# Sorted experts: first product with standing weights from a ScalarE copy, no turns of the gated rows

### What does this kernel compute?

```python
def _L1_ffn_ref(x, scale, centroids, up_w, down_w):
    skip = x
    xn = _rms_norm(x, scale)
    ids = jnp.argmin(_dist2(xn, centroids), axis=-1)
    out = jnp.zeros_like(x)
    for e in range(N_EXPERTS):
        h = jnp.einsum('bsd,dh->bsh', xn, up_w[e])
        a, g = jnp.split(h, 2, axis=-1)
        y = jnp.einsum('bsh,hd->bsd', a * jax.nn.silu(g), down_w[e])
        out = jnp.where((ids == e)[..., None], y, out)
    return out + skip
```

### Which lines change?

The first product is made turned: ScalarE copies the tile's expert from `up` into `wt` (two buffers, two halves), two tiles ahead, the copies of 128 x 128 pieces of it are the weights, and `xT` (128 columns) moves. The result has the hidden values on partitions, so the gated `u` is used by the second product as it is. The turns into `pz` and the copy to `uT` are gone. The wait for the experts' load (`u_in`) moves from TensorE to ScalarE.

```diff
-    uT, ysb = sb("uT4", [P, 2, FC, P]), sb("ysb", [P, YR, D])
+    wt, ysb = sb("wt", [P, 2, 2, DC, F1]), sb("ysb", [P, YR, D])
...
-        def half(j, h, e, sig):
+        def half(j, h, sig):
+            pe.wait_ge(w_up, 2 * j + 2 - h)
             pe.wait_ge(t_up, DC * NG + j + 1)
             if j >= 2:
                 pe.wait_ge(gated, j - 1)
-            for c in range(DC):
-                m = pe.matmul(ph[:, j % 2, h, :], xT[:, j % 2, c, :], up[:, e, c, h * F1:(h + 1) * F1],
-                              start=(c == 0), stop=(c == DC - 1))
+            for f in range(FC):
+                for c in range(DC):
+                    m = pe.matmul(ph[:, j % 2, h, f * P:(f + 1) * P], wt[:, j % 2, h, c, f * P:(f + 1) * P],
+                                  xT[:, j % 2, c, :], start=(c == 0), stop=(c == DC - 1))
             m.then_inc(sig, 1)
-
-        def turn_u(j):
...
-                m = pe.transpose(pz[:, f * P:(f + 1) * P], u[:, j % 2, f * P:(f + 1) * P], ident[:, :])
-            m.then_inc(z_pe, 1)
 
         def second(j, e):
...
-            pe.wait_ge(z_up, j + 1)
+            pe.wait_ge(gated, j + 1)
...
-                m = pe.matmul(py[:, 0:D], uT[:, j % 2, f, :], down[:, e, f, :], start=(f == 0), stop=(f == FC - 1))
+                m = pe.matmul(py[:, 0:D], u[:, j % 2, f * P:(f + 1) * P], down[:, e, f, :], start=(f == 0), stop=(f == FC - 1))
...
         turn_x(0)
-        pe.wait_ge(u_in, 16 * E1)
...
-            half(j, 1, now, up_g)
-            turn_u(j - 1)
-            half(j, 0, now, up_a)
+            half(j, 1, up_g)
+            half(j, 0, up_a)
             turn_x(j + 1)
             second(j - 1, last)
...
+        def weights(j):
+            if not is_tile(j):
+                return
+            e = act.value_load(texp_i[0:1, j:j + 1], min_val=0, max_val=E1 - 1)
+            for h, used in ((1, up_g), (0, up_a)):
+                if j >= 2:
+                    act.wait_ge(used, j - 1)
+                act.activation(wt[:, j % 2, h], up[:, e, :, h * F1:(h + 1) * F1], ACT.Copy).then_inc(w_up, 1)
...
-        def turned_u(j):
...
-            act.activation(uT[:, j % 2].rearrange("p f s -> p (f s)"), pz[:, :], ACT.Copy).then_inc(z_up, 1)
...
+        act.wait_ge(chosen, 2)
+        act.wait_ge(u_in, 16 * E1)
+        weights(0)
+        weights(1)
         for j in range(MT):
             tanh(j)
-            turned_u(j - 1)
-        turned_u(MT - 1)
+            weights(j + 2)
...
         def gate(j):
...
-                dve.wait_ge(z_pe, j - 1)
+                dve.wait_ge(y_pe, j - 1)
```

More of the change, by code:

```diff
@@ L2193, in phase_4 @@
     y_out = [sem(f"y_out{q}") for q in range(YR)]
-    res_up, up_a, up_g, thd, half_up, gated, z_pe, z_up, y_pe, y_up = (
-        sem(n) for n in ("res_up", "up_a", "up_g", "thd", "half_up", "gated", "z_pe", "z_up", "y_pe", "y_up"))
+    res_up, up_a, up_g, thd, half_up, gated, w_up, y_pe, y_up = (
+        sem(n) for n in ("res_up", "up_a", "up_g", "thd", "half_up", "gated", "w_up", "y_pe", "y_up"))
     block = ctx.enter_context(nc.Block())
@@ L2251, in half, with second @@
                 pe.wait_ge(gated, j - 1)
-            for c in range(DC):
-                m = pe.matmul(ph[:, j % 2, h, :], xT[:, j % 2, c, :], up[:, e, c, h * F1:(h + 1) * F1],
-                              start=(c == 0), stop=(c == DC - 1))
+            for f in range(FC):
+                for c in range(DC):
+                    m = pe.matmul(ph[:, j % 2, h, f * P:(f + 1) * P], wt[:, j % 2, h, c, f * P:(f + 1) * P],
+                                  xT[:, j % 2, c, :], start=(c == 0), stop=(c == DC - 1))
             m.then_inc(sig, 1)
-        def turn_u(j):
+        def second(j, e):
             if not is_tile(j):
@@ L2261, in turn_u @@
             if j:
-                pe.wait_ge(z_up, j)
-            for f in range(FC):
-                m = pe.transpose(pz[:, f * P:(f + 1) * P], u[:, j % 2, f * P:(f + 1) * P], ident[:, :])
-            m.then_inc(z_pe, 1)
-        def second(j, e):
-            if not is_tile(j):
-                return
-            pe.wait_ge(z_up, j + 1)
-            if j:
                 pe.wait_ge(y_up, j)
             for f in range(FC):
-                m = pe.matmul(py[:, 0:D], uT[:, j % 2, f, :], down[:, e, f, :], start=(f == 0), stop=(f == FC - 1))
+                m = pe.matmul(py[:, 0:D], u[:, j % 2, f * P:(f + 1) * P], down[:, e, f, :], start=(f == 0), stop=(f == FC - 1))
             m.then_inc(y_pe, 1)
@@ L2321, in _ @@
             last = now
-        turn_u(MT - 1)
         second(MT - 1, last)
```

### What did one profiled run look like?

One profiled execution on the slowest core, in us unless ns is written; L12 is line 12 of the kernel. 1 busy time (PEld: TensorE's weight loads), 2 busy tenths in 40 slices (PEclk: granted clock), 3 DMA queues, 4 the chain that ended last, 5 costly groups with the idle time before them and its releaser, 6 DMA issues. The chain is left out here.

```text
span 996.9 us, 22868 instructions
## 1 busy us (share of the span) xinstructions
PE 928.6 (93%) x7535; PEld 785.5 (79%) x7535; DVE 737.1 (74%) x2237; ACT 519.0 (52%) x1498; POOL 466.1 (47%) x641
## 2 busy tenths in 40 slices
PE   3999999999999999987999999999999996499997
PEld 3788888888888787986898899998899983266664
DVE  3789999999998675876677777887777767545552
ACT  1888888888888677754333444333444324011111
POOL 8677776777675477763122212122312221344432
PEclk9999999999999899997999999999999995599999
DMA  9301001000100112227100003400000007311110
GB/s 266 106 24 33 19 20 30 27 19 20 35 5 3 36 60 70 82 69 239 59 1 1 1 26 99 125 8 13 20 1 1 1 1 290 117 36 41 38 36 7
DMA packets 39541, 51.90 MB, mean 52 GB/s; under 512 B 6028, under 2 KB 35489, under 8 KB 39427
## 3 DMA queue, kind: packets, MB, share of 16 engines
q1 hardware_dynamic: 37410, 45.82, 14.8%
q0 software_dynamic: 2016, 4.64, 1.7%
HBM read 46.74 MB, written 4.62 MB: 52 GB/s over the span
## 5 line engine op out<-in xcount | busy, mean ns | idle before, releaser
L626 ACT ACTIVATE cx<-cT,nmax 112x375 f32<-112x375 f32 x256 | 153.3, 601 | 10.8 <-DVE nmax L822 8.5
L814 DVE CUSTOM_DVE_ANT_0 cT<-ps,maskf 112x375 f32<-112x375 f32 x256 | 128.1, 542 | 7.9 <-PE ps L341 7.2
L2071 POOL TENSOR_TENSOR tr<-hT,wihT 128x448 f32<-128x448 f32 x24 | 27.8, 1158 | 213.6 <-ACT wihT L1749 213.6
L354 PE MATMUL pt<-ident,cx 112*125 112x112 f32 x768 | 122.8, 283 | 3.3 <-DVE eT L830 1.7
L354 PEld LDWEIGHTS pt<-ident,cx 112*125 112x125 f32 x768 | 100.9, 188 | 26.4 <-issue 17.6
L1722 ACT ACTIVATE e<-pc,nb,kr 125x112 f32<-125x112 f32 x144 | 62.2, 442 | 52.5 <-DVE nb L1838 52.5
L2253 PE MATMUL e_ph<-e_up,e_xT 128*128 x168 | 80.8, 606 | 1.7 <-DVE e_xT L2475 1.7
L2351 ACT ACTIVATE e_th<-e_ph 128x512 f32<-128x512 f32 x21 | 12.6, 598 | 112.7 <-PE e_ph L2253 112.7
L940 DVE SCALAR_TENSOR_TENSOR x_ext<-ps,gates,x_ext 112x256 f32<-112x256 f32 x128 | 52.8, 477 | 24.6 <-PE ps L516 24.4
L1591 PEld LDWEIGHTS pc<-qT,cT 128*125 128x125 f32 x576 | 68.2, 189 | 3.3 <-ACT e L1722 1.2
L1602 PE MATMUL pu<-cx,e 125*112 125x257 f32 x288 | 70.4, 381 | 0.0
(11 more groups left out here) (354 smaller groups left out, 2744.4 us busy)
## 6 DMA issues: line engine op xcount, KB each, us to landing
e_up<-in_up_dram SPq DMA_DIRECT2D x8, 1024.0 KB, 14.2
ctxT<-in_ctxT_dram SPq DMA_DIRECT2D x16, 375.0 KB, 3.0
cx<-in_ctx_dram SPq DMA_DIRECT2D x48, 125.0 KB
cT<-in_ctxT_dram SPq DMA_DIRECT2D x16, 375.0 KB
rows<-in_ctx_dram SPq DMA_DIRECT2D x12, 375.0 KB
down<-in_down_dram SPq DMA_DIRECT2D x8, 512.0 KB, 7.2
down<-in_w_dram SPq DMA_DIRECT2D x2, 1024.0 KB, 11.6
x_rows<-x_ext SPq DMA_DIRECT2D x4, 455.0 KB, 3.4
```

The source lines that it names most:

```text
L354: m = pe.transpose(pt[:KP, j % 2, kt * S:(kt + 1) * S], ex[:, i % RING, kt * KP:(kt + 1) * KP], ident[:S, :S])
L626: act.activation(ex[:, i % RING, :], sm[:, i % RING, :], ACT.Exp, bias=nmax[par][:, i % H:i % H + 1], accum_out=esum[par][:, h:h + 1]).the ...
L814: dve.tensor_tensor_reduce(sm[:, i % RING, :], ps[:S, j, 0:KEYS], maskf[par][:], 1.0, -3.4028234e38, ALU.mult, ALU.max, mx[par][:, i % H:i ...
```

### What were the times without the change?

| what | before |
|---|---|
| time, median of 3 runs (lowest to highest) | 997.77 us (997.07 to 1000.11) |
| time of the profiled execution | 998.62 us |
| its span | 996.9 us |
| TensorE (PE) busy over the span | 928.6 us (93%) |
| ScalarE (ACT) busy over the span | 519.0 us (52%) |
| granted TensorE clock, 840 to 862 us | 0.50 |
| granted TensorE clock, 876 to 984 us | 1.00 |
| first product, L2253, PE | 168 instructions, 80.8 us |
| second product, L2274, PE | 168 instructions, 39.8 us |
| turns of the gated rows, L2264, PE | 84 instructions, 12.6 us |
| tanh of 128x512, L2351, ACT | 21 instructions, 12.6 us, 598 ns each |
| ScalarE busy, 876 to 984 us | 19.68 us of 108.00 |
| weight load of the scores, L1591, PEld | 189 ns each |
| score product, L1591, PE | 272 ns each, one after the other overlapped |

### What happened to the run time?

The edit saved 0.75% of the run time.

The changed kernel takes 991.25 us (median of four runs, 990.63 to 992.33) against 998.09 us for the kernel before on the same chip (997.07 to 1000.11): a ratio of 0.9925, with a 95% interval of 0.9906 to 0.9943.

The account below looks back on a forecast made before the run. TensorE's own stream, never idle in the loop over 21 tiles, was taken to set the time; 5.7 us from the loop plus 1.4 us at the end made 7.1 us less, giving 991.0 us, range 987 to 996.5.

Parts of the forecast that it names:

- the four turns of the gated rows: TensorE's loop over the 21 tiles: removing these turns takes away 0.43 us per tile.
- The pace of the new product: First product in 128-column instructions: 0.112 us each, so both halves take 3.58 us where halves and turns took 3.87.
- The way to the other side: First product: full 128-column weight loads don't hide, 0.144 us each, 0.74 us per tile more, about 1,011 us; slower 0.09.
- The end of the kernel: Last second product, 3.10 us after the one before: the turn and ScalarE's copy behind it go, another 1.4 us less.
- The loop's extra 0.3 us: Measured against the forecast for TensorE's loop: 0.29 us less per tile, 5.7 us over 20 tiles.
- ScalarE's copies: Two new copies of 1,024 elements a tile, 1.2 us each, fit ScalarE's idle time beside the tanh; first hidden behind the gather.

### Why was the prediction right?

**The main cause.** The time fell because TensorE, which has no idle time in the loop from the second tile's products to the last but one second product, lost the four turns of the gated rows and paid back a third of that through the finer cut of the first product. A tile went from 5.82 to 5.51 us, 0.30 us less, and 20 tiles of that are the 6.06 us measured between the second tile's start and the end of the loop, out of 6.3 us of span. With the turns put back into the changed kernel it took 1001.48 us, 0.29% more than the kernel before (998.48 us beside it); with the turns and ScalarE's copy of them taken out of the kernel before, and its products as they were, it took 989.69 us. So the dropped turns are the whole gain, 0.44 us per tile, and the product made turned is a cost of 0.14 us per tile that buys them.

**The pace of the new product** was forecast at 0.112 us an instruction, from score products with 125-column weights and 112 moving columns at 0.109 us. It measured 0.1116 us: 3.57 us for the halves of a tile, against a forecast of 3.58. The reason given, that the weight load shows when only 128 columns follow it, was borne out by halving the columns: 64 instructions of 64 columns kept 0.111 us each, and the halves took 7.09 us instead of 3.57. Products of other stages with weights of 112, 125 and 128 columns start every 0.098, 0.109 and 0.112 us, the first of them with a single column moving, so the pace goes with the columns of the weights; that comparison is across stages. The 128 columns alone would need 0.107 us at the old product's rate (0.43 us for 512), so the load is barely the longer of the two, and the 0.14 us per tile are 32 times the 0.0044 us by which the new instructions are longer than 128 columns of the old product (3.43/32 = 0.1072 us). The Trainium skill, "TensorE: Matmul & The Clock Gate", section "LDWEIGHTS (loading the stationary operand)", gives a weight load as its columns divided by 1.2 in ns, an estimate of 107 ns for 128 columns. At the full clock the trace agrees within 5% (111.6 ns with 128 moving columns, 111 with 64). At half clock the same instructions came every 214 ns, and there the measurement decides. The same page's "Back-to-back issue gap" states some 81 ns for a pair of load and product at 128 moving columns; these float32 products took 111.6, and the measurement decides.

**The way to the other side**, full 128-column weights that come at 0.144 us, did not occur: 0.1116 us is 22% under it. The row had been misread: 0.144 us is the busy time of the query product divided by its instructions, and each group of eight counts its last instruction whole. At the full clock a group fills 1.06 us, 0.275 of that the last one's, so its instructions start every 0.112 us, the very pace that the first product then took; two early groups, of 2.05 and 1.57 us, raise the average further. Had the pace been 0.121 us or more, the product would have eaten the whole 0.43 us of the turns.

**The end of the kernel** was the mis-sized term. The forecast took the last second product to follow the one before it at once when the turn and ScalarE's copy go, 1.4 us less. It measured 0.49 us (3.10 to 2.61 us between the two starts). Behind the copy stood another wait that the copy had hidden: both second products write one bank, and the last may not start before VectorE has read the other's result. With the last result alone sent to a free bank the two starts stood 1.73 us apart, as forecast. The loop's extra 0.3 us (6.06 against 5.7 forecast) made up part of the missing 0.9, and the first tile, under the rising clock, gave back 0.24. So 6.3 us came of the 7.1 forecast in the profiled span, and 6.8 between the medians. That 991.25 us lies so close to the forecast 991.0 is in part luck: the errors have both signs, the runs of the changed kernel spread over 1.7 us, and 7.1 us taken from the 997.77 us on record before the change would have given 990.7.

**ScalarE's copies** were forecast at 1.2 us each and hidden. They take 1.06 us each and are over 2.59 us before the next tanh; the loop's TensorE rows show no wait for them. At the second tile's start the trace names the copy as what ended 1.06 us of TensorE's idle time, but that tile's copies were long over (863.64, with the wait until 871.51), and the kernel before shows the same 1.07 us there with `e_xT` named. It is the wait for the turned input in both: VectorE's copy of it ends at 871.37 (870.95 and 0.42 us), 0.14 us before the product, and at 871.12 in the kernel before, 0.15 us before.

### What carries over to other kernels?

Turning a product round, so that its result is laid out as the next product needs it, is worth the turns it saves minus what the shorter moving side costs; price that side from a row with weights as wide and a moving side as short, and by the starts of its instructions and not by its average, because here the weight load, and not the moving columns, set the pace at 128 columns and fewer. At 128 float32 columns the two were within 5% here; at 64 the product took twice as long.

When a step at the end of a chain is dropped, look for the next wait behind it (here a single result bank) before its whole duration is counted as saved.

### What was not expected of the hardware?

With each instruction of the first product cut in two of 64 moving columns, the granted clock stayed at half for the first two tiles. Windows of that run: stretch, its us, busy time of the engines, granted clock, DMA share, GB/s.

```profile
863.00:868.00 5.00, 5.00 (x24) 5.00 (x24) 1.00 (x2) 0.00 (x0) 2.98 (x4) 0.50 0.37 83
868.00:873.00 5.00, 5.00 (x25) 5.00 (x25) 0.69 (x1) 1.65 (x2) 0.00 (x0) 0.50 0.00 0
...
883.00:888.00 5.00, 5.00 (x25) 5.00 (x25) 0.69 (x1) 1.65 (x2) 0.00 (x0) 0.50 0.00 0
888.00:893.00 5.00, 5.00 (x23) 4.91 (x24) 0.84 (x2) 0.82 (x1) 0.00 (x0) 0.50 0.00 0
893.00:898.00 5.00, 5.00 (x33) 4.51 (x32) 1.41 (x4) 0.23 (x1) 1.23 (x2) 0.82 0.02 5
```

TensorE counts as busy throughout both tiles' products (863.00 to 876.68 and 878.17 to 891.85), yet the clock is at 0.50 (the lower of its two levels, 1.2 GHz) until 894 us and rises only after the first second product, with 256 moving columns, has begun at 892.27: 0.60 from 894 to 895 us, 1.00 from 895 to 896. In the changed kernel, with 128 columns, it rose within the first tile (0.50 from 866 to 868 us, 0.86 from 868 to 870). Once at full, the clock held through later stretches of 64 columns (1.00 from 900 to 910 us). A busy row is thus no promise of the full clock; that cost some 12.6 us here, by the time from the first tile to the third. The pace that the weight load sets slows down with the clock: the 64 instructions took 13.7 us at half clock and 7.09 at full. Why the clock waited was not tried.
